# Leaving out TensorE's waits that an earlier wait already implies, in a two-layer preactivation kernel

## The chip, the cores and the metric

The kernel runs on the 8 cores of one Trainium2 chip. Each core works on 4 of the 32 images and no core talks to another. The metric is the device time of the slowest core, in microseconds (us), as the median of several runs. One more execution is profiled; rows and lines from it are what the argument below goes by. "L661" is line 661 of the kernel before.

## The reference, cut to what matters

The input x has the shape 32 x 64 x 128 x 128 in float32. There are two layers, both of the form x + f(normalize(x)).

```python
x = x + conv3x3(sign(gn(x)), sign(w0))                      # layer 0
h = einsum('oc,bchw->bohw', w_in, gn(x))                    # layer 1: 64 -> 256 channels
hf = rfft2(h in blocks of 8 x 8) * fft_params               # per channel and frequency
h = irfft2(hf)
h = conv2d(h, w_dw, 3x3 depthwise, 256 channels)
x1, x2 = split(h, 2, axis=1)
x = x + einsum('oc,bchw->bohw', w_out, gelu(x1) * x2)
```

`gn` normalizes over groups of two channels and all pixels of an image.

## The kernel before, in words

A core's 4 images are cut into 64 strips of 8 rows (`N` = 64 strips, 16 per image). After a start in which the first 19 convolutions of layer 0 are made ahead, one loop runs over steps t. In step t TensorE works on several strips at once, each at another stage. The order in which each engine goes through its part of a step is written out by hand, and the engines meet only at semaphores. For TensorE a step is, in this order:

1. `mix(t, 0)`: channel mix of the first half of strip t, spectra to `mixed_h` (L652).
2. `pixels(t-1, 0, 0)`: back from the spectrum to pixels, `filtered` to the PSUM bank `fresh` (L661).
3. `start_taps(t-3)`: six taps of the depthwise convolution for the first 128 channels, `band` to `sums` (L670).
4. `turn(t+1)`: transposes of x (L633).
5. `mix(t, 1)` and `pixels(t-1, 0, 1)`.
6. `spectrum`: the turned x to its spectrum, `turned` to `side` (L639).
7. `pixels(t-1, 1, 0)`, then `project(t-4)`: the output projection (L691), then `pixels(t-1, 1, 1)`.
8. `conv`: layer 0's convolution of a strip further on (L619, L623, L625), up to strip 63.

There are thus four calls of `pixels` per strip, numbered by q (half of the strip) and c (half of the channels). All four write the one bank `fresh`, so each must wait until ScalarE has copied the previous one into `plane` (L482, semaphore `kept`). The bank `side` is shared in turn by transposes, spectrum, projection and convolution; its users follow one another by the semaphore `side_free`. ScalarE (ACT) copies PSUM out: L451 the convolution, L455 the turned x, L465 and L467 the spectrum, L474 `mixed_h`, L482 `fresh`, L526 the projection. It also seeds the second half's sums (L504), makes one tap's product (L509) and the GELU (L514). In ScalarE's own order L509 stands after L467 and before the copy of `pixels(t-1, 1, 0)`. VectorE (DVE) adds the other taps (L835), GpSimd (POOL) scales the spectra (L365, semaphore `framed`) and does the sums at the end (L372, L378, L382, L386).

How a wait gets into TensorE's queue matters here. A matmul instruction carries one wait of its own. If two `wait_ge` calls stand ahead of it, the first one named is carried by the matmul, and the second becomes a semaphore instruction of its own, ahead of the matmul, with the line of that `wait_ge`. In the trace it is an `EVENT_SEMAPHORE` on `PEldq`, the sequencer of TensorE's weight loads. So in `pixels` the wait for `framed` is carried by the matmul, and the wait for `kept` is a separate instruction (L659).

Of the kernel before, what the change touches and what calls it, by code (L numbers as in the profile page):

```python
# [18 lines left out]
STRIPS = H // PS  # L19
# [12 lines left out]
BAND_RING = 2  # L32
# [3 lines left out]
STAT_LEAD, SIGN_LEAD, CONV_LEAD, STEP_LEAD = 36, 21, 19, 1  # L36
FIRST_CONVS = CONV_LEAD
# [68 lines left out]
def bank_uses():  # L106

    order = [(-1, name) for name in ("M0", "G", "M1", "T", "S0", "S1", "D")]
    for t in range(N + 4):
        work = side_work(t)  # L110
        for name, there in (("T", "step" in work), ("D", "step" in work), ("M", "mean" in work),
                            ("S0", "spread" in work), ("P", t >= 4), ("C", "conv" in work),
                            ("S1", "spread" in work)):
            if there:
                order.append((t, name))
    return {use: n + 1 for n, use in enumerate(order)}


USES = bank_uses()


def place(n):

    return divmod(n, STRIPS)


def preact_layers(nc, x, w0, w_in, w_dw, w_band, fft, w_out, square, pick, out):
    ctx = ExitStack()
    with ctx:
# [3 lines left out]
        def sem(name):  # L133
            return ctx.enter_context(nc.semaphore(name))
# [62 lines left out]
        band_in = [sem(f"band_in{k}") for k in range(BAND_RING)]  # L197
# [5 lines left out]
        side_free = sem("side_free")  # L203
# [7 lines left out]
        signed = sem("signed")  # L211
# [3 lines left out]
        framed = sem("framed")  # L215
# [27 lines left out]
        def strip_x(m):  # L243
            return X[:, (m // 2) % X_RING, PAIRS * (m % 2):PAIRS * (m % 2) + PAIRS, :]
# [8 lines left out]
        def x1_ready(eng, m):  # L253
            if m < FIRST_CONVS:
                eng.wait_ge(first_x1, m + 1)
            else:
                eng.wait_ge(x1_done, m - FIRST_CONVS + 1)
# [335 lines left out]
        def _(pe):  # L593
            def side_bank(use):
                pe.wait_ge(side_free, use - 1)
# [17 lines left out]
            def conv(bank, m):  # L613

                _, s = place(m)
                pe.wait_ge(signed, min(m // 2 + 1 + m % 2, STRIPS // 2 * (m // STRIPS + 1)))
                row = 1 + PAIRS * s
                for dx in range(3):
                    nc.tensor.matmul(bank, w_conv[:, 128 * dx:128 * dx + 128], signs[:, row:row + PAIRS, dx:dx + W],  # L619
                                     start=(dx == 0), stop=False)  # L620
                for dx in range(3):
                    of = w_conv[:, 384 + C * dx:384 + C * dx + C]
                    nc.tensor.matmul(bank[64:128], of[0:64], signs[0:64, row + 1:row + 1 + PAIRS, dx:dx + W],  # L623
                                     start=False, stop=(dx == 2))
                    last = nc.tensor.matmul(bank[0:64], of[64:128], signs[64:128, row - 1:row - 1 + PAIRS, dx:dx + W],  # L625
                                            start=False, stop=(dx == 2))
                return last

            def turn(n, use):
                side_bank(use)  # L630
                x1_ready(pe, n)
                for r in range(PAIRS):
                    last = nc.tensor.transpose(side[:, 128 * r:128 * r + 128], strip_x(n)[:, r, :], ident)  # L633
                last.then_inc(side_full, 1)
# [7 lines left out]

            def mix(n, q):
                u = 2 * n + q
                pe.wait_ge(side_free, USES[n - STEP_LEAD, "D"])
                if u - 1 < 2 * FIRST_FRAMES:
                    pe.wait_ge(framed, u)
                else:
                    pe.wait_ge(copied, u - 2 * FIRST_FRAMES)
                for i in range(2):  # L650
                    for p in range(2):
                        last = nc.tensor.matmul(mixed_h[:, p, i, :], spectra[64 * p:64 * p + 64, n % 2, 2 * q + i, :],  # L652
                                                w_in_sb[64 * p:64 * p + 64, :], start=True, stop=True)
                last.then_inc(mixed, 1)

            def pixels(n, q, c):
                u = 2 * n + q
                pe.wait_ge(framed, u + 1)
                pe.wait_ge(kept, 4 * n + 2 * q + c)  # L659
                for r in range(4):  # L660
                    last = nc.tensor.matmul(fresh[:, r, :], filtered[:, u % UNITS, 2 * (r % 2) + r // 2, HID * c:HID * c + HID],  # L661
                                            to_pixels, start=True, stop=True)
                last.then_inc(fresh_full, 1)

            def pe_taps(n, q, rows, columns):

                pe.wait_ge(band_in[n % BAND_RING], 192 * (n // BAND_RING + 1))
                for dx in range(columns):
                    for g in range(4):
                        last = nc.tensor.matmul(rows[QUAD * g:QUAD * g + QUAD], diagonals[0:3 * QUAD, 4 * dx + g, :],  # L670
                                                band[0:3 * QUAD, n % BAND_RING, g, 4 * q:4 * q + 4, dx:dx + W],
                                                start=(dx == 0), stop=(dx == columns - 1))
                return last

            def start_taps(n):
                if n == 0:
                    pe.wait_ge(first_x1, FIRST_CONVS)
                pe.wait_ge(tapped, taps_done(n - 1, 0))
                pe_taps(n, 0, sums[0][:, 0:4, :], PE_COLUMNS)
                pe_taps(n, 1, sums[0][:, 4:8, :], PE_COLUMNS).then_inc(started, 1)  # L680

            def last_taps(q):
                pe.wait_ge(copied, 2 * (N - FIRST_FRAMES))
                pe_taps(LAST, q, mixed_h[:, q].rearrange("p a (r w) -> p (a r) w", w=W), 3).then_inc(last_started, 1)
# [27 lines left out]
            def first_conv(m):  # L712
                pe.wait_ge(first_x1, max(m - 3, 0))
                conv(first_bank[m % 4], m).then_inc(first_full, 1)
# [3 lines left out]
            sums_mean(1, USES[-1, "M1"])  # L718
            first_conv(STRIPS - 1)
            turn(0, USES[-1, "T"])  # L720
            first_conv(STRIPS)
            own_mean(0, USES[-1, "S0"])
# [5 lines left out]
            for t in range(N + 4):  # L728
                work = side_work(t)
                if real(t):  # L730
                    mix(t, 0)
                if real(t - 1):
                    pixels(t - 1, 0, 0)
                if real(t - 3) and t - 3 < LAST:
                    start_taps(t - 3)
                if "step" in work:
                    turn(t + 1, USES[t, "T"])
                if real(t):
                    mix(t, 1)
                if real(t - 1):  # L740
                    pixels(t - 1, 0, 1)
# [6 lines left out]
                if real(t - 1):  # L748
                    pixels(t - 1, 1, 0)
# [4 lines left out]
                if "conv" in work:  # L754
                    side_bank(USES[t, "C"])
                    conv(side[:, :], work["conv"]).then_inc(side_full, 1)
# [200 lines left out]
```

## Time and profile before

| | before |
|---|---|
| median of 3 runs | 1005.18 us (1004.97 to 1005.22) |
| the profiled execution, own time | 1005.31 us |
| its slowest core (core 7), first to last instruction | 1003.5 us |
| TensorE matmuls busy | 910.1 us (91%) |
| TensorE weight loads busy | 527.8 us (53%) |
| VectorE busy | 852.9 us (85%) |
| GpSimd busy | 723.0 us (72%) |
| ScalarE busy | 688.9 us (69%) |
| semaphore instructions of L659 in TensorE's queue | 256 |

The span of a core is a little shorter than the execution's own time, since what lies before its first and after its last instruction isn't in it. Busy shares are means over a start, a long steady part and an end. The matmuls' ends are modelled, so a TensorE that shows as busy can still have small holes between groups; those are read from the starts.

### The profile page before, as it was taken

Reading aid. Unit: us, or ns where it says so; the run is one execution under the profiler, and the core shown is the slowest. Engines: PE = TensorE matmul, PEld = TensorE weight load, DVE = VectorE, ACT = ScalarE, POOL = GpSimd, SP = SyncE. Lnnn points to the kernel's source line nnn. Section 1 sums busy time; section 2 is a strip of 40 time slices with the busy share of each in tenths; the row PEclk is TensorE's granted clock in tenths of the full one; section 3 lists DMA queues with packets and bytes.
Section 4 is the critical chain, followed back from the end, with each engine's and each line's share of the span. In section 5 each row is a group of like instructions: output and inputs, shape, how many; then the busy total and the mean of one; then the engine's idle time right before and its main releaser. Section 6 shows DMA issues by size and latency. Waiting matters only on the chain.

```text
span 1003.5 us, 18586 instructions; the slowest of 8 cores (999.5 to 1003.5 us)
## 1 busy us (share of the span) xinstructions
PE 910.1 (91%) x6766; PEld 527.8 (53%) x6766; DVE 852.9 (85%) x762; ACT 688.9 (69%) x1018; POOL 723.0 (72%) x379
## 2 busy tenths in 40 slices
PE   0889999999999999999999999999999999999974
PEld 0246555555555555555555555555565555655531
DVE  0564898888889889888988988889999999999998
ACT  3736877777677776777767677776767676766652
POOL 0001678878887877887788787788788878888772
PEclk9999999999999999999999999999999999999996
DMA  9909468777777877566666666456556666575671
GB/s 200 208 2 205 113 142 179 172 156 159 158 152 161 191 164 163 134 154 141 140 152 143 144 147 149 116 131 145 123 133 139 141 137 155 129 167 132 144 167 41
DMA packets 123549, 146.22 MB, mean 146 GB/s; under 512 B 16500, under 2 KB 98628, under 8 KB 123460
## 3 DMA queue, kind: packets, MB, share of 16 engines
q1 hardware_dynamic: 123460, 145.04, 65.2%
q8 instruction: 55, 0.90, 0.4%
q14 instruction: 34, 0.28, 0.1%
HBM read 25.96 MB, written 16.78 MB: 43 GB/s over the span
## 4 chain that ended last, share of the span: by engine, by line
PE 72%; ACT 10%; issue 9%; DVE 6%; SPq 2%; DMA 1%; ACTq 0%; DVEq 0%
PE sums L670 21%; PE fresh L661 20%; PE mixed_h L652 13%; DVE sums L835 5%; PE side L639 4%; ACT plane L482 4%; ACT spectra L467 4%; PE side L633 3%; PE side L623 3%; PE side L619 3%; SPq L300 2%; PE sums L623 1%; PE sums L619 1%; DMA w_band_sb<-in_w_band 1%; ACT spectra L465 1%
## 5 line engine op out<-in xcount | busy, mean ns | idle before, releaser
L835 DVE SCALAR_TENSOR_TENSOR sums<-plane,w_dw_sb,sums 128x1024 f32<-128x1024 f32 (+1 forms) x516 | 638.8, 1273 | 90.9 <-ACT sums L504 82.9
L661 PE MATMUL fresh<-sq,filtered 128*128 128x128 f32 x2048 | 293.0, 286 | 34.3 <-ACT plane L482 34.3
L661 PEld LDWEIGHTS fresh<-sq,filtered 128*128 128x128 f32 x2048 | 247.8, 191 | 131.8 <-issue 125.0
L365 POOL TENSOR_TENSOR filtered<-copied_h,gains 128x1024 f32<-128x1024 f32 x122 | 289.2, 2370 | 4.2 <-PE fresh L661 2.5
L670 PE MATMUL sums<-band,diagonals 96*32 96x512 f32 x2016 | 231.1, 599 | 4.4 <-DVE gate L835 4.4
L382 POOL TENSOR_TENSOR X<-projected,X 128x512 f32<-128x512 f32 x63 | 81.2, 1289 | 158.8 <-ACT projected L526 158.8
L482 ACT COPY plane<-fresh 128x512 f32<-128x512 f32 x256 | 150.5, 588 | 64.0 <-PE fresh L661 59.8
L378 POOL TENSOR_TENSOR gate<-second,gate 128x1024 f32<-128x1024 f32 x63 | 148.5, 2358 | 10.0 <-ACT gate L514 0.8
L372 POOL TENSOR_TENSOR second<-product,second 128x1024 f32<-128x1024 f32 x63 | 150.5, 2389 | 4.9 <-DVE second L835 4.9
L652 PE MATMUL mixed_h<-w_in_sb,spectra 64*128 64x256 f32 x1024 | 145.2, 402 | 1.0 <-DVE filtered L810 1.0
L474 ACT COPY copied_h<-mixed_h 128x1024 f32<-128x1024 f32 x122 | 122.6, 1005 | 32.1 <-PE mixed_h L652 32.1
L670 PEld LDWEIGHTS sums<-band,diagonals 96*32 96x32 f32 x2016 | 59.0, 109 | 127.0 <-issue 114.8
L455 ACT COPY turned<-side 128x512 f32<-128x512 f32 x64 | 37.5, 586 | 106.9 <-PE side L633 106.9
L652 PEld LDWEIGHTS mixed_h<-w_in_sb,spectra 64*128 64x128 f32 x1024 | 88.2, 186 | 38.5 <-issue 29.5
L835 DVE SCALAR_TENSOR_TENSOR second<-plane,w_dw_sb,sums 128x1024 f32<-128x1024 f32 (+1 forms) x65 | 81.7, 1259 | 0.0
L386 POOL TENSOR_TENSOR X<-from_side,X 128x512 f32<-128x512 f32 x45 | 58.4, 1297 | 31.3 <-ACT from_side L451 31.3
L835 DVE SCALAR_TENSOR_TENSOR gate<-plane,w_dw_sb,sums 128x1024 f32<-128x1024 f32 x63 | 80.3, 1275 | 0.0
L504 ACT ACTIVATE sums<-plane,w_dw_sb 128x1024 f32<-128x1024 f32 x64 | 71.4, 1116 | 7.7 <-DVE second L835 7.7
L691 PE MATMUL side<-gate,w_out_sb 128*64 128x512 f32 x252 | 68.9, 625 | 6.2 <-POOL gate L378 4.3
L509 ACT ACTIVATE product<-plane,w_dw_sb 128x1024 f32<-128x1024 f32 x64 | 73.2, 1144 | 0.2 <-POOL second L372 0.2
L639 PE MATMUL side<-sq,turned 128*128 128x128 f32 x512 | 67.8, 275 | 0.2 <-ACT stat L431 0.2
L514 ACT ACTIVATE gate<-gate 128x1024 f32<-128x1024 f32 x63 | 65.9, 1046 | 0.0
(81 smaller groups left out, 682.2 us busy)
## 6 DMA issues: line engine op xcount, KB each, us to landing
band<-plane SPq DMA_DIRECT2D x768, 130.0 KB, 2.5
X<-in_x SPq DMA_DIRECT2D x64, 256.0 KB, 4.9
result<-X SPq DMA_DIRECT2D x126, 128.0 KB, 2.5
stat_x<-in_x SPq DMA_DIRECT2D x32, 256.0 KB, 5.4
filtered<-in_w SPq DMA_DIRECT2D x1, 288.0 KB, 8.4
sq<-in_square SPq DMA_DIRECT2D x1, 256.0 KB, 6.3
result<-X SPq DMA_DIRECT2D x4, 64.0 KB, 2.1
w_in_sb<-in_w_in SPq DMA_DIRECT2D x1, 128.0 KB
```

The source lines that it names most:

```text
L365: nc.gpsimd.tensor_tensor(filtered[:, u % UNITS, :, :], copied_h[:, u % 2, :, :], gains[:, :].unsqueeze(1).broadcast_to([128, 4, 2 * HID]) ...
L372: nc.gpsimd.tensor_tensor(second[:, :, :], product[:, :, :], second[:, :, :], ALU.add).then_inc(joined, 1)
L378: nc.gpsimd.tensor_tensor(g, flat(second[:, :, :]), g, ALU.mult).then_inc(gated, 1)
L382: nc.gpsimd.tensor_tensor(flat(strip_x(n)), projected[:, :], flat(strip_x(n)), ALU.add).then_inc(result_done, 1)
L474: nc.scalar.copy(copied_h[:, u % 2].rearrange("p a b -> p (a b)"), mixed_h[:, :, :, :].rearrange("p a b c -> p (a b c)")).then_inc(copied, 1)
L482: nc.scalar.copy(plane[:, c, top:top + 4, 1:W + 1], fresh[:, :, :]).then_inc(kept, 1)
L509: nc.scalar.activation(product[:, :, :], window(n, 1, ADDED_TAP, 0, PS), ACT.Copy, scale=w_dw_sb[:, 1, ADDED_TAP:ADDED_TAP + 1]).then_inc( ...
L639: last = nc.tensor.matmul(side[:, 128 * r:128 * r + 128], turned[:, r, :], to_spectrum, start=True, stop=True)
L652: last = nc.tensor.matmul(mixed_h[:, p, i, :], spectra[64 * p:64 * p + 64, n % 2, 2 * q + i, :], w_in_sb[64 * p:64 * p + 64, :], start=Tru ...
L661: last = nc.tensor.matmul(fresh[:, r, :], filtered[:, u % UNITS, 2 * (r % 2) + r // 2, HID * c:HID * c + HID], to_pixels, start=True, stop ...
L670: last = nc.tensor.matmul(rows[QUAD * g:QUAD * g + QUAD], diagonals[0:3 * QUAD, 4 * dx + g, :], band[0:3 * QUAD, n % BAND_RING, g, 4 * q:4 ...
L835: nc.vector.scalar_tensor_tensor(out=goes, in0=window(n, c, tap, row, rows), scalar=w_dw_sb[:, c, tap:tap + 1], in1=there, op0=ALU.mult, o ...
```

## The change

Six kinds of wait on TensorE are left out in the steady part, because an earlier wait of the same engine already covers what they wait for; nothing else changes, and the order of the matmuls is the same.

```diff
             def conv(bank, m):
-                pe.wait_ge(signed, min(m // 2 + 1 + m % 2, STRIPS // 2 * (m // STRIPS + 1)))
+                if m < FIRST_CONVS + 2:
+                    pe.wait_ge(signed, min(m // 2 + 1 + m % 2, STRIPS // 2 * (m // STRIPS + 1)))
...
             def turn(n, use):
                 side_bank(use)
-                x1_ready(pe, n)
+                if n < CONV_LEAD + 2:
+                    x1_ready(pe, n)
...
             def mix(n, q):
                 u = 2 * n + q
-                pe.wait_ge(side_free, USES[n - STEP_LEAD, "D"])
+                if q == 0:
+                    pe.wait_ge(side_free, USES[n - STEP_LEAD, "D"])
                 if u - 1 < 2 * FIRST_FRAMES:
                     pe.wait_ge(framed, u)
-                else:
+                elif q:
                     pe.wait_ge(copied, u - 2 * FIRST_FRAMES)
...
             def pixels(n, q, c):
                 u = 2 * n + q
-                pe.wait_ge(framed, u + 1)
+                if c == 0:
+                    pe.wait_ge(framed, u + 1)
                 pe.wait_ge(kept, 4 * n + 2 * q + c)
...
             def pe_taps(n, q, rows, columns):
-                pe.wait_ge(band_in[n % BAND_RING], 192 * (n // BAND_RING + 1))
+                if q == 0:
+                    pe.wait_ge(band_in[n % BAND_RING], 192 * (n // BAND_RING + 1))
```

Since only the second of two waits is a separate instruction, leaving out one of two removes a separate instruction each time, whichever of the two it was. The one that is left is then carried by the matmul. Per steady strip the separate instructions of `conv` (L616), `turn` (L257), `mix` (L649, twice) and `pixels` with c = 1 (L659, twice) go. In `pe_taps` with q = 1 the wait left out was carried by a matmul, and no instruction goes.

On TensorE, at the end of a step, from the spectrum to the projection and the last `pixels`: `turned` is the transposed x, `gate` the gated channels. Before:

```order
L639 MATMUL side<-sq,turned 128x128 x3
L661 MATMUL fresh<-sq,filtered 128x128 [waits kept,framed]
L661 MATMUL fresh<-sq,filtered 128x128 x3
L691 MATMUL side<-gate,w_out_sb 64x512 [waits gated,side_free]
L691 MATMUL side<-gate,w_out_sb 64x512
L661 MATMUL fresh<-sq,filtered 128x128 [waits kept,framed]
L661 MATMUL fresh<-sq,filtered 128x128 x3
L619 MATMUL side<-signs,w_conv 128x512 [waits signed,side_free]
```

The same place of the changed kernel, whose line numbers are higher (L643 is L639, L668 is L661, L699 is L691, L621 is L619):

```order
L643 MATMUL side<-sq,turned 128x128 x3
L668 MATMUL fresh<-sq,filtered 128x128 [waits kept,framed]
L668 MATMUL fresh<-sq,filtered 128x128 x3
L699 MATMUL side<-gate,w_out_sb 64x512 [waits gated,side_free]
L699 MATMUL side<-gate,w_out_sb 64x512
L668 MATMUL fresh<-sq,filtered 128x128 [waits kept]
L668 MATMUL fresh<-sq,filtered 128x128 x3
L621 MATMUL side<-signs,w_conv 128x512 [waits side_free]
```

Of two names in brackets the first is the separate instruction and the last the one that the matmul carries. Nothing has moved; the last `pixels` and the convolution have one name less, and `kept`, separate before, is now the matmul's own.

On TensorE in the middle of a step, from `mix(t, 1)` to the spectrum. Before:

```order
L652 MATMUL mixed_h<-w_in_sb,spectra 128x256 [waits copied,side_free]
L652 MATMUL mixed_h<-w_in_sb,spectra 128x256 x3
L661 MATMUL fresh<-sq,filtered 128x128 [waits kept,framed]
L661 MATMUL fresh<-sq,filtered 128x128 x3
L639 MATMUL side<-sq,turned 128x128 [waits side_free]
```

And changed (L658 is L652):

```order
L658 MATMUL mixed_h<-w_in_sb,spectra 128x256 [waits copied]
L658 MATMUL mixed_h<-w_in_sb,spectra 128x256 x3
L668 MATMUL fresh<-sq,filtered 128x128 [waits kept]
L668 MATMUL fresh<-sq,filtered 128x128 x3
L643 MATMUL side<-sq,turned 128x128 [waits side_free]
```

Here too two separate instructions are gone and the one wait that is left is the matmul's own.

## Rows read from the trace of the kernel before

**Rows 1.** Cores: span and mean granted clock of TensorE.

```profile
core 0: 999.5 us, clock 0.990
core 7: 1003.5 us, clock 0.991
```

**Rows 2.** The chain that ended last: start us, us, what; one strip, 517 to 532.3.

```profile
517.56 0.14 issue
517.69 1.13 PE fresh L661 x8
...
522.39 3.57 PE sums L670 x32
...
528.70 0.91 PE side L639 x8
...
529.89 0.67 ACT spectra L467
530.56 0.10 ACT product L509
530.66 0.83 issue
531.49 0.59 ACT plane L482
532.09 0.14 issue
532.22 0.35 PE fresh L661
```

**Rows 3.** TensorE's waits, 70 to 946: us in total, times, longest.

```profile
PE fresh L661 <- ACT plane L482: 32.0, 59, 1.6
```

**Rows 4.** Timeline 515.0 to 517.7: start us, us, engine, line, what.

```profile
515.36 0.67 ACT L467 ACTIVATE spectra<-side,rstd 128x504 f32<-128x504 f32 x1
516.09 0.20 PEld L691 LDWEIGHTS side<-gate,w_out_sb 128*64 128x64 f32 x4 [0.21 <-ACT spectra L467]
516.97 0.58 ACT L482 COPY plane<-fresh 128x512 f32<-128x512 f32 x1
517.43 0.60 ACT L526 COPY projected<-side 128x512 f32<-128x512 f32 x1
...
517.66 0.19 PEld L661 LDWEIGHTS fresh<-sq,filtered 128*128 128x128 f32 x1 [1.38 <-issue]
```

**Rows 5.** Timeline 62.1 to 62.42, the start, same columns.

```profile
62.20 0.16 ACT L431 COPY stat<-side 128x1 f32<-128x1 f32 x1 [2.98 <-PE side L599]
62.41 0.19 PEld L639 LDWEIGHTS side<-sq,turned 128*128 128x128 f32 x1 [0.33 <-ACT stat L431]
```

**Rows 6.** Timeline 505.1 to 505.4, same columns.

```profile
504.63 0.59 ACT L451 COPY from_side<-side 128x512 f32<-128x512 f32 x1 [0.83 <-PE side L625]
505.33 0.19 PEld L599 LDWEIGHTS side<-stat,sq 128*128 128x128 f32 x1 [1.23 <-issue]
```

**Rows 7.** Source lines, whole span: count, ns min/median/max, first to last start.

```profile
L659 PEldq EVENT_SEMAPHORE  x256: 51/51/51, 71.1 to 968.2; - x128
...
L616 PEldq EVENT_SEMAPHORE  x64: 51/51/51, 29.7 to 706.8; - x64
...
L649 PEldq EVENT_SEMAPHORE  x121: 51/51/51, 96.1 to 950.2; - x121
...
L257 PEldq EVENT_SEMAPHORE  x45: 51/51/51, 316.6 to 936.5; - x45
```

**Rows 8.** The same for three lines in windows of one strip.

```profile
L616 PEldq EVENT_SEMAPHORE  x1: 51/51/51, 517.7 to 517.7; - x1
L649 PEldq EVENT_SEMAPHORE  x1: 51/51/51, 524.8 to 524.8; - x1
L659 PEldq EVENT_SEMAPHORE  x1: 51/51/51, 525.3 to 525.3; - x1
```

**Rows 9.** Timelines of TensorE around two edges between groups.

```profile
518.43 0.39 PE L661 MATMUL fresh<-sq,filtered 128*128 128x128 f32 x2
518.66 0.38 PE L619 MATMUL side<-signs,w_conv 128*128 128x512 bf16 x1
...
513.79 0.39 PE L661 MATMUL fresh<-sq,filtered 128*128 128x128 f32 x2
514.01 0.28 PE L639 MATMUL side<-sq,turned 128*128 128x128 f32 x1
```

**Rows 10.** Busy us of the engines in one strip each, with PEclk.

```profile
517.69:532.22 14.53, 13.99 (x105) 8.15 (x106) 11.46 (x10) 10.71 (x16) 11.88 (x6) 1.00 0.56 130
840.43:853.54 13.11, 12.57 (x96) 7.69 (x97) 12.40 (x11) 9.09 (x14) 10.64 (x5) 1.00 0.61 142
```

**Rows 11.** The chain in the last 50 us.

```profile
959.77 1.13 ACT sums L504
...
972.38 1.13 ACT sums L504
```

**Rows 12.** The chain at the start.

```profile
66.27 1.24 DVE filtered L810
67.51 0.14 issue
67.64 1.13 PE mixed_h L652 x8
```

## The prediction

> **What bounds the kernel now.** I read the cores first, then the chain that ended last, then who TensorE waits for, and only then single rows. The cores lie between 999.5 and 1003.5 us with the same clock [rows 1], so one core stands for all. The busy shares (TensorE's matmuls 91%, VectorE 85%) don't say whether an instruction in TensorE's queue costs anything, so the chain matters. In the steady part it repeats strip by strip. The last `pixels` of a step starts at 517.69 and the next one at 532.22, so a strip takes 14.53 us. In between TensorE works without a hole that anything but itself explains, up to the end of the spectrum at 528.70 + 0.91 = 529.61. Then the chain goes over to ScalarE: L467, L509, the copy L482 of `pixels(1, 0)` to 532.09, a further 0.14 us, and TensorE again [rows 2]. The strip is thus one closed ring, 12 us on TensorE and some 2.6 on ScalarE and on the hand-overs, with one place where TensorE really waits. The waits confirm the place: 59 times between 70 and 946, `fresh` waits for the copy into `plane`, 32.0 us in all [rows 3]. After strip 63's convolution the ring is shorter, 13.11 us, without the convolution's part. The other engines have room in it: VectorE is busy 11.46 of 14.53 and 12.40 of 13.11 us, GpSimd 11.88 of 14.53, and TensorE's clock is 1.00 in both [rows 10]. Only in the last 50 us is VectorE the bound: its strips there follow every 972.38 - 959.77 = 12.61 us [rows 11]. So VectorE alone would allow 0.50 us less per strip than the shorter ring takes.
>
> **The change, part by part.** Per steady strip six separate semaphore instructions go, of 0.051 us each [rows 7]. What each is worth depends on whether TensorE's array is standing still while the sequencer deals with it.
>
> *Four or five of them are passed ahead of time.* `conv`'s separate wait runs at 517.7, its first matmul starts at 518.66. `mix(t, 1)`'s runs at 524.8 and that of `pixels(0, 1)` at 525.3, while the taps that began at 522.39 still fill the array to 525.96 [rows 8, 2, 9]. The sequencer is about 1 to 2 us ahead of the array there, and an instruction of 0.051 us out of such a lead costs nothing. The edges show the same. From the last matmul of `pixels` to the first of the next group it is 0.11 to 0.12 us, by starts, both where a separate wait stands between (L619) and where none does (L639). The pair of matmuls at 518.43 covers 0.39 and one takes 0.28, so the second starts at 518.54, and L619 at 518.66; likewise 513.90 and 514.01 for L639 [rows 9]. I cost `conv`, `turn`, both `mix` and `pixels(0, 1)` at nothing, and so too the carried wait of `pe_taps`. What hides them is the queue of matmuls ahead of the array. Where that cover is missing, each would cost up to 0.06 us, as worked out next.
>
> *One is at the place where TensorE waits.* In `pixels(1, 1)` the wait for `kept` is the separate instruction, and it is the one that ends last. The copy L482 ends at 516.97 + 0.58 = 517.55, and the first weight load starts at 517.66: 0.11 us. Another wait that goes by a separate instruction gives the same: L451 ends at 505.22, the load follows at 505.33, 0.11 us [rows 4, 6]. Where the wait that ends last is carried by the matmul it is shorter. For the projection the carried wait is `side_free`: L467 ends at 516.03, the load starts at 516.09, 0.06 us [rows 4]. For a spectrum in the start, with the same 128x128 weights as `pixels`, L431 ends at 62.36 and the load starts at 62.41, 0.05 us [rows 5]. After the change `kept` is carried by the matmul in `pixels(1, 1)`, so I expect 0.05 us in place of 0.11: 0.06 us less, which is the separate instruction's own 0.051 and its hand-over.
>
> The Trainium skill's page "Perfetto Trace Analysis", section "Per-engine timelines", has the mechanism. A TensorE instruction is pushed into a wait queue and the sequencer goes on to the next one, whereas after a sequencer-only instruction the next is fetched only when it has ended. By that alone the price is the instruction's 0.051 us, 59 x 0.051 = 3.0 us, against the 3.5 us of the rows. The rest of the text doesn't use it.
>
> *The sum.* All 59 waits of [rows 3] lie in the ring and none of the ring's other parts changes, so each gives its 0.06 us to the end: 59 x 0.06 = 3.54. In the start `mix(0, 1)` waits for VectorE's L810 by a separate instruction, on the chain, 0.14 us from end to first matmul as in the ring [rows 12]. It becomes a carried wait too: 0.06. That makes 60 places and 3.6 us. The profiled execution took 1005.31 us and would take 1001.7. The median of the three runs, 0.13 lower, goes to 1005.18 - 3.6 = **1001.6 us**.
>
> *The bounds of this price.* The rows have two decimals, so 0.06 may be 0.05 to 0.07: 3.0 to 4.2 us. Below, the carried wait could be as slow as the separate one at this place: nothing. Above, the load could start before the wait is over, so that only the matmul waits. The loads of one group follow each other at 0.11 us (as in the edges of [rows 9]), so that 0.11 more would be saved per strip.
>
> *What is late next.* With `pixels(1, 1)` 0.06 us earlier, `conv` behind it needs `side` free: it starts at 518.66, and the copy of the projection, L526, has left `side` free at 518.03 [rows 4, 9], 0.63 us before. Everything else in the ring is shifted with it. VectorE has 0.50 us of room in the shorter ring and more in the longer one, so 0.06 doesn't reach it. In the last 50 us VectorE is the bound, and it starts from a time that is earlier by the whole sum.
>
> **The rivals.**
>
> *Every separate instruction costs its time.* Then the six per strip are worth all they take. L659 stands 256 times, of which the half with c = 1 goes; of L616's 64 the 21 first ones stay, of L257's 45 the first two, and L649's 121 all go [rows 7]. That is 128 + 43 + 43 + 121 = 335, and 335 x 0.051 = 17.1 us, 988.1 us. For it speaks that TensorE is the busiest engine, and that all stand in its queue. Against it speaks that the separate waits run 1 us and more before the matmul behind them, and that both edges are alike [rows 8, 9]. Chance 0.03.
>
> *Weights are loaded ahead of the carried wait.* Then 59 x (0.06 + 0.11) + 0.06 = 10.1 us, 995.1 us. Against it: the carried waits at L639 and L691 that really waited show the load, too, only after the release [rows 4, 5]. The Trainium skill's "TensorE: Matmul & The Clock Gate", section "Step-by-step: what each phase is for", says that weight loads are pulled ahead of matmuls in flight; by that rule it would come out so, and the trace disagrees for a load that waits. Chance 0.03.
>
> *No gain.* Either the release of `kept` reaches the queue no sooner than the separate instruction at this place, or another wait turns up right behind it within 0.06 us. That gives 1005.2 us, and half of the effect would be 1003.4. For it: the shorter latency is seen for other semaphores and other matmuls, never for this pair. Against it: it is the same in two places so far apart as L639 and L691. Chance 0.12.
>
> *Slower.* A group whose only wait is now carried could lose the overlap of its first weight load with the matmuls before it, since the load can't be let through until the wait has been looked at. The places are `mix(t, 1)` and `pixels(0, 1)`, where the array is busy until the group starts. The price is one load pitch, 0.11 us, each: 2 x 0.11 - 0.06 = 0.16 us per strip, 59 times: + 9.4 us, 1014.6 us. It decides from 0.06 us lost per strip on. Against it: L639 has nothing but a carried wait today, and follows `pixels` at the 0.11 us of a full queue [rows 9]. Both groups had a carried wait before too. Chance 0.03.
>
> **How the numbers follow.** The forecast has 0.79, with a range of its own of 1000.9 to 1002.3 (4.2 to 3.0 us, each with 0.1 for the scatter of medians). The rivals have 0.03, 0.03, 0.12 and 0.03. A difference of under 0.2%, 2.0 us, is about what can't be told from no change; the forecast is 0.36%. Faster: 0.79 + 0.03 + 0.03 = 0.85. Same: 0.12. Slower: 0.03. The range goes from 1000.6 to 1003.3, the latter for a gain of half the size; outside lie the two large gains, the slower case and most of "no gain", together under 0.2.
>
> **What the changed kernel's profile would show.** The chain must still turn at the copy L482 and the last `pixels`, with the entry "issue" of 0.14 between them at 0.05 to 0.08, and strips of 14.47 and 13.05 us. The wait of `fresh` for the copy into `plane` must still be there 59 times before 946 us or so. The edges with no wait must be as before; if they became shorter, the first rival holds in part. Of L659's 256 separate instructions 128 must be left. The prediction is wrong if the ring keeps 14.53 us though `kept` is carried, or if a wait for `side` or for VectorE's taps takes over in it.

## The result and the profile after

The changed kernel takes 1000.84 us (median of 6 runs, 1000.38 to 1001.46), the kernel before 1005.59 us (6 runs). The ratio is 0.9952, with a 95% interval of 0.9939 to 0.9965: 4.8 us less, between 3.5 and 6.1. The forecast of 3.6 us lies inside that interval, at its lower end. In some executions of the kernels below the cores of one die run TensorE at a lower granted clock (0.82 to 0.91 on average for 0.99) and take longer; the ratios leave these out, the medians don't.

The cores first (span, mean granted clock of TensorE), the fastest and the slowest of the changed kernel:

```profile
core 4: 996.9 us, clock 0.990
core 6: 998.8 us, clock 0.991
```

In the profiled execution before, the eight spans have a mean of 1001.6 us and a maximum of 1003.5 [rows 1]; after, 998.0 and 998.8. So in this pair the mean core gained 3.6 us and the slowest one 4.7. More executions say the same: the mean core takes 998.1 us over the six of the changed kernel and 1001.9 over the 36 of the kernel before that went into the ratios of the experiments, 3.8 us less. The rest of the 4.8 is that the slowest core lies closer to the mean one. Why it does is taken up at the end of this section and in the account of the prediction.

The chain of the changed kernel over the same strip as in [rows 2] (start us, us, what):

```profile
514.21 0.59 ACT plane L482
514.80 0.04 issue
514.84 1.16 PE fresh L668 x8
...
519.57 3.57 PE sums L678 x32
...
525.88 0.91 PE side L643 x8
...
527.07 0.67 ACT spectra L467
...
528.67 0.59 ACT plane L482
529.27 0.04 issue
529.31 0.38 PE fresh L668
```

The ring is the same, piece by piece, and takes 529.31 - 514.84 = 14.47 us instead of 14.53. The only entries that differ are the two at the release: "issue" 0.04 for 0.14, and the eight matmuls behind it 1.16 for 1.13. The timeline shows why (start us, us, engine, line, what):

```profile
514.21 0.58 ACT L482 COPY plane<-fresh 128x512 f32<-128x512 f32 x1
...
514.84 0.19 PEld L668 LDWEIGHTS fresh<-sq,filtered 128*128 128x128 f32 x1 [1.32 <-ACT plane L482]
514.84 0.38 PE L668 MATMUL fresh<-sq,filtered 128*128 128x128 f32 x1 [0.43 <-ACT plane L482]
```

The weight load starts 0.05 us after the copy's end, at 514.79, where it took 0.11 before [rows 4]. The first matmul is recorded together with its load, no longer 0.03 behind it, but the ones after it keep their distance to the load. That is why "issue" fell by 0.10 and the ring by 0.06.

In the shorter ring after strip 63's convolution (13.11 us before [rows 10]) the copies of `pixels(1, 0)` follow each other like this:

```profile
848.61 0.59 ACT plane L482
...
861.66 0.59 ACT plane L482
```

That is 861.66 - 848.61 = 13.05 us, again 0.06 less. The place in the start that the prediction counted as the sixtieth, `mix(0, 1)` behind VectorE [rows 12], has become shorter too, with an "issue" of 0.04 for 0.14:

```profile
64.95 1.23 DVE filtered L818
66.19 0.04 issue
```

TensorE's waits between 70 and 946 us and the separate instructions that are left answer to [rows 3] and [rows 7]:

```profile
PE fresh L668 <- ACT plane L482: 26.4, 57, 1.5
```

```profile
L666 PEldq EVENT_SEMAPHORE  x128: 51/51/51, 69.7 to 961.6; - x128
```

The remaining 128 are those of `pixels` with c = 0.

Where the 3.6 us of a core lie, and where the rest of the slowest core's 4.7, is seen from the transposes, one group per strip. Core 7 before and after (count, ns of one, first and last start):

```profile
L633 PE MATMUL side<-sq,X x256: 272/273/331, 57.4 to 939.6; 128*128 128x128 f32 x128
```

```profile
L637 PE MATMUL side<-sq,X x256: 272/273/332, 55.0 to 933.8; 128*128 128x128 f32 x128
```

From the first strip's to the last strip's it is 882.2 us before and 878.8 after, 3.4 less; over the eight cores the mean of this stretch fell by 3.3. On core 6, 57 of the 63 gaps from one strip's transposes to the next are shorter by 0.05 to 0.07 us, one in the start by 0.09, four are unchanged, and one is 0.34 longer, where the taps waited for a DMA.

But core 7 also got to its first transposes 2.4 us sooner. On core 2 it is the other way round:

```profile
L633 PE MATMUL side<-sq,X x256: 272/273/332, 53.5 to 935.9; 128*128 128x128 f32 x128
```

```profile
L637 PE MATMUL side<-sq,X x256: 272/273/332, 55.2 to 933.6; 128*128 128x128 f32 x128
```

It began 1.7 us later after the change, and gained 4.0 between the marks. What sets a core's start shows in TensorE's wait for the first weights, in the kernel before on core 7 and on core 2 (us in total, times, longest):

```profile
PE side L599 <- DMA filtered<-in_w: 27.3, 1, 27.3
```

```profile
PE side L599 <- DMA filtered<-in_w: 24.2, 1, 24.2
```

Of the 3.9 us between the two cores' first transposes 3.1 are there already. None of the waits that were changed stands ahead of this one. In both profiled executions the slowest core is the one whose transposes began last (57.4 us before, 56.0 after), and the metric takes that one.

### The profile page after: what moved, and what is told of

Read it like the earlier page. It is cut to its first block, busy times and chain, and to the rows that moved or that the text cites. A ratio compares the mean times of both kernels' runs of the same rounds, so it can differ in the third digit from the quotient of the medians.

```text
span 998.8 us, 18247 instructions; the slowest of 8 cores (996.9 to 998.8 us)
## 1 busy us (share of the span) xinstructions
PE 911.9 (91%) x6766; PEld 527.6 (53%) x6766; DVE 852.9 (85%) x762; ACT 688.8 (69%) x1018; POOL 723.2 (72%) x379
## 4 chain that ended last, share of the span: by engine, by line
PE 73%; ACT 10%; issue 8%; DVE 4%; SPq 3%; DMA 1%; ACTq 0%; DVEq 0%
PE sums L678 21%; PE fresh L668 21%; PE mixed_h L658 13%; PE side L643 4%; ACT plane L482 4%; ACT spectra L467 4%; PE side L637 4%; PE side L625 3%; DVE sums L843 3%; PE side L621 3%; SPq L300 2%; PE sums L625 1%; PE sums L621 1%; DMA band<-plane 1%; SPq L281 1%
## 5 line engine op out<-in xcount | busy, mean ns | idle before, releaser
L668 PE MATMUL fresh<-sq,filtered 128*128 128x128 f32 x2048 | 294.7, 287 | 28.9 <-ACT plane L482 28.7
L668 PEld LDWEIGHTS fresh<-sq,filtered 128*128 128x128 f32 x2048 | 247.8, 191 | 128.1 <-ACT plane L482 81.2
L658 PE MATMUL mixed_h<-w_in_sb,spectra 64*128 64x256 f32 x1024 | 145.2, 402 | 0.9 <-DVE filtered L818 0.9
L658 PEld LDWEIGHTS mixed_h<-w_in_sb,spectra 64*128 64x128 f32 x1024 | 88.1, 186 | 38.4 <-issue 29.2
L699 PE MATMUL side<-gate,w_out_sb 128*64 128x512 f32 x252 | 68.9, 625 | 6.7 <-POOL gate L378 4.8
L509 ACT ACTIVATE product<-plane,w_dw_sb 128x1024 f32<-128x1024 f32 x64 | 73.2, 1144 | 0.2 <-POOL second L372 0.2
L643 PE MATMUL side<-sq,turned 128*128 128x128 f32 x512 | 67.8, 275 | 0.2 <-ACT stat L431 0.2
```

Of the source, the lines that this page charges most:

```text
L509: nc.scalar.activation(product[:, :, :], window(n, 1, ADDED_TAP, 0, PS), ACT.Copy, scale=w_dw_sb[:, 1, ADDED_TAP:ADDED_TAP + 1]).then_inc( ...
L643: last = nc.tensor.matmul(side[:, 128 * r:128 * r + 128], turned[:, r, :], to_spectrum, start=True, stop=True)
```

## The experiments

Each kernel was timed beside the kernel before on the same chip. "Ring" is the time from strip to strip in the stage with convolution.

| kernel | median us | ratio to before, 95% interval | ring us | from the copy's end to the weight load |
|---|---|---|---|---|
| the change | 1000.84 | 0.9952 (0.9939 to 0.9965) | 14.47 | 0.05 |
| one wait alone | 1001.88 | 0.9968 (0.9956 to 0.9979) | 14.47 | 0.05 |
| the five others | 1004.29 | 0.9989 (0.9979 to 0.9998) | 14.53 | 0.11 |
| order swapped | 1001.87 | 0.9965 (0.9952 to 0.9978) | 14.46 | 0.05 |
| third wait, one instruction | 1002.85 | 0.9977 (0.9967 to 0.9986) | 14.48 | 0.07 to 0.08 |
| fourth wait, two instructions | 1011.23 | 1.0057 (1.0045 to 1.0070) | 14.64 | 0.23 |

### One wait alone

```diff
             def pixels(n, q, c):
-                pe.wait_ge(framed, u + 1)
+                if not (q and c):
+                    pe.wait_ge(framed, u + 1)
                 pe.wait_ge(kept, 4 * n + 2 * q + c)
```

> The kernel before, with one edit: pixels(1, 1) no longer waits for framed, so kept is the wait that its first matmul carries. One separate instruction less per strip of the six. Theory of the place (only the wait that ends last costs): strips of 14.47 and 13.05 us, the first weight load 0.05 us after the copy L482, 3.6 us less than before, about 1002, as much as the whole change. Theory of the count (each separate instruction costs the same): one sixth of the measured 4.7 us, 0.8 us less, and strips of 14.52 us.

The ratio is 0.9968, 3.2 us less. The chain of this kernel:

```profile
514.50 0.59 ACT plane L482
515.09 0.04 issue
515.13 1.16 PE fresh L662 x8
...
529.60 1.16 PE fresh L662 x8
```

529.60 - 515.13 = 14.47 us. One of six instructions does what all six did to the ring. The mean core takes 998.3 us. The count theory's 0.8 us (a ratio of 0.9992) is outside the interval.

### The five others

```diff
# in the changed kernel
-                if c == 0:
+                if c == 0 or q:
                     pe.wait_ge(framed, u + 1)
```

> The changed kernel with pixels(1, 1), and pixels(1, 1) alone, as before: framed carried, kept separate. Five of the six separate instructions per strip stay out. Place: strips of 14.53 and 13.11 us as before, the load 0.11 us after the copy, no difference from before beyond 0.3 us. Count: five sixths of 4.7 us, 3.9 us less, strips of about 14.48 us. If the difference between the measured 4.7 us and my 3.6 us comes from the other five, 1.1 us less than before.

```profile
515.87 0.59 ACT plane L482
516.46 0.14 issue
516.59 1.13 PE fresh L668 x8
...
530.40 0.59 ACT plane L482
530.99 0.14 issue
531.12 0.35 PE fresh L668
```

The ring is that of before, 531.12 - 516.59 = 14.53 us, the release takes its 0.14 again, and between 70 and 946 us `fresh` waits for the copy 59 times and 32.0 us in all, to the digit what [rows 3] had. The time is lower by 1.1 us all the same, with an interval that just leaves out zero (0.2 to 2.1 us), and the mean core by 0.6 (1001.3 for 1001.9). The steady strips don't hold it: from the first transposes to the last the mean of the eight cores is 882.3 us, for 882.2 before. The start holds 0.09 of it, since `mix(0, 1)` has lost its separate wait in this kernel too. The other 0.5 stays open.

### Swapped, none removed

```diff
             def pixels(n, q, c):
+                if q and c:
+                    pe.wait_ge(kept, 4 * n + 2 * q + c)
+                    pe.wait_ge(framed, u + 1)
+                else:
+                    pe.wait_ge(framed, u + 1)
+                    pe.wait_ge(kept, 4 * n + 2 * q + c)
-                pe.wait_ge(framed, u + 1)
-                pe.wait_ge(kept, 4 * n + 2 * q + c)
```

> The kernel before, with the two waits of pixels(1, 1) in the other order: kept first, so that the matmul carries it, framed second, as the separate instruction. The number of instructions is that of before. Place: the separate one now waits for something long done and is passed ahead of time, strips of 14.47 and 13.05 us, 3.6 us less than before. Count: no difference from before, strips of 14.53 us.

```profile
515.49 0.59 ACT plane L482
516.08 0.04 issue
516.13 1.16 PE fresh L665 x8
...
530.59 0.71 PE fresh L665 x4
```

530.59 - 516.13 = 14.46 us and 3.5 us less, with as many instructions in the queue as before. The gain is in which of two waits the matmul carries, and no instruction has to go for it.

### The cost taken twice, first attempt

```diff
                 pe.wait_ge(framed, u + 1)
                 pe.wait_ge(kept, 4 * n + 2 * q + c)
+                if q and c and u >= 2 * FIRST_FRAMES:
+                    pe.wait_ge(copied, u - 2 * FIRST_FRAMES + 1)
```

> The kernel before, with one more separate wait in pixels(1, 1), behind that for kept, for a copy that ended a step ago. The suspected cost is taken twice: place, 0.05 to 0.06 us more from the copy L482 to the load (0.16 to 0.17 us), strips of 14.59 us, 57 places, 3 to 3.5 us more than before. If the 0.06 us were the latency of the semaphore's arrival and not the sequencer's time for an instruction, no change here, 14.53 us.

It got faster, by 2.3 us, against both theories. Of three waits the matmul carries the first, and the other two became one separate instruction with two waits: L659 stands 195 times instead of 256, L661 has the other 61, and no instruction was added. The experiment had not doubled anything. Its separate instructions for `pixels(1, 1)` (L661; ns min/median/max) and the load behind one of them:

```profile
L661 PEldq EVENT_SEMAPHORE  x61: 1343/1499/1732, 116.4 to 963.3; - x61
```

```profile
146.30 0.58 ACT L482 COPY plane<-fresh 128x512 f32<-128x512 f32 x1
...
146.95 0.19 PEld L663 LDWEIGHTS fresh<-sq,filtered 128*128 128x128 f32 x1 [1.33 <-issue]
```

The instruction is now recorded from some 1.5 us before the release to the release itself. The load follows the copy's end by 0.07 us. That it starts early because one of its two waits is already fulfilled, and that the 0.051 us of an instruction with one wait are spent ahead of time by this, is my reading and not shown. The trace shows the long record and the shorter hand-over, not what the sequencer does inside.

### The cost taken twice, second attempt

```diff
                 pe.wait_ge(framed, u + 1)
+                if q and c and u >= 2 * FIRST_FRAMES:
+                    pe.wait_ge(copied, u - 2 * FIRST_FRAMES + 1)
                 pe.wait_ge(kept, 4 * n + 2 * q + c)
+                if q and c and u >= 2 * FIRST_FRAMES:
+                    pe.wait_ge(mixed, u + 1)
```

> The run before this one did not take the cost twice: its two later waits came out as one instruction with two waits, no instruction was added, and strips were 14.48 us, 0.05 shorter. Here four waits stand in pixels(1, 1), and what comes out is: separate instruction with kept alone, a second separate instruction with two waits long fulfilled, and the matmul with framed. One instruction more per strip than before, behind the wait that ends last. Place: 0.16 to 0.19 us from the end of the copy L482 to the first weight load in place of 0.11, strips of 14.58 to 14.61 us, 3 to 4.5 us more than before. If what counts is not the number of instructions behind the release but that a two-wait instruction starts early: no more than 14.53 us.

```profile
L661 PEldq EVENT_SEMAPHORE  x1: 51/51/51, 520.5 to 520.5; - x1
L663 PEldq EVENT_SEMAPHORE  x1: 51/51/51, 520.6 to 520.6; - x1
```

```profile
519.85 0.59 ACT plane L482
520.44 0.25 issue
520.69 1.13 PE fresh L665 x8
...
534.49 0.59 ACT plane L482
535.09 0.25 issue
```

One added wait stands ahead of `kept` and one behind it. Over the whole run L661, which is `kept`'s line here, stands 256 times as before, always with 0.051 us, and L663 another 61 times. So `kept` kept an instruction of its own, and a second one stands behind it, between release and load. "Issue" is 0.25 us instead of 0.14, and the ring (534.49 - 519.85) 14.64. The second one costs 0.11 us, more than the 0.06 of the first one and more than its own 0.051. Over 57 strips that is 6.3 us; measured are 5.7, with an interval of 4.5 to 7.0. My expectation had the sign and was too small: 0.05 to 0.08 us per strip and 3 to 4.5 in all. Why the second instruction costs more than the first one stays open.

The Trainium skill's page "Perfetto Trace Analysis", section "Per-engine timelines", says that after a sequencer-only instruction the next one is fetched only when it is done, and that a TensorE instruction waits in a queue of its own while the sequencer goes on. The trace agrees in its sign: the load follows the release by 0.05 us where the matmul carries the wait, by 0.11 behind one separate instruction and by 0.23 behind two. The profiled length of the instruction, 0.051, isn't its price: 0.06 for one and 0.11 for another behind it.

### Taking away the place where TensorE waits

If the cost counts only where TensorE stands still, it must vanish when that wait does. ScalarE's product L509 stands ahead of the copy of `pixels(1, 0)`, and the ring goes through it for no reason of data. Two kernels move it, on top of the changed waits.

```diff
# ScalarE's step, first kernel
-                if real(t - 3):
-                    multiply(t - 3)
                 if real(t - 1):
                     keep_pixels(t - 1, 1, 0)
+                if real(t - 3):
+                    multiply(t - 3)
                 if real(t - 4) and t - 4 < LAST:
                     keep_projection(t - 4)
# second kernel: multiply(t - 3) behind keep_projection(t - 4) instead
```

> The changed kernel with one edit on ScalarE: the product L509 moved from ahead of the copy of pixels(1, 0) to just behind it. Theory: the ring goes through L509 only because it stands ahead of that copy, which could start when its pixels end, some 0.8 us sooner. But L509 now stands ahead of the projection's copy L526, and the next convolution waits for that copy: about 14.2 us per strip with convolution, and about 12.6 us (VectorE's bound) without. About 984 us. If the ring is held by something else (VectorE's taps, the filtered spectra), no gain, 1001 us.

> The same with the product L509 moved further, behind the projection's copy L526 and ahead of the copy of pixels(1, 1). Theory: ring without L509, 13.7 us per strip with convolution (VectorE needs some 13.3), 12.6 us without. About 962 us. If ScalarE's later work (the copy of pixels(1, 1), seed L504) now comes too late for VectorE, the gain is less, 975 to 1000 us.

They take 981.37 us (0.9758, interval 0.9743 to 0.9772) and 976.83 us (0.9714, 0.9700 to 0.9727), where I had expected about 984 and about 962. The first has strips of 14.16 us, and in them the convolution waits for the projection's copy, as expected (timeline, same columns as above):

```profile
521.90 0.57 ACT L526 COPY projected<-side 128x512 f32<-128x512 f32 x1
...
522.53 0.11 PEld L621 LDWEIGHTS side<-signs,w_conv 128*128 128x128 bf16 x2 [0.21 <-ACT projected L526]
```

The second has 13.97 us, not 13.7: what holds it now is TensorE alone. Its chain over the place of the old wait:

```profile
513.67 1.01 PE fresh L668 x8
514.68 0.01 issue
514.69 1.08 PE side L699 x4
515.77 1.09 PE fresh L668 x8
```

I had priced the ring without ScalarE's L509 but not asked whether TensorE's own groups, put end to end, were longer than that. They are, by 0.3 us, and over some 45 strips that is most of the 15 us by which I was too low.

### The waits of before, without the place

```diff
# TensorE as in the kernel before, six separate instructions per strip more
# ScalarE as in the second kernel above
```

> All of TensorE's waits as in the kernel before, the six separate instructions per strip included, but with ScalarE's product L509 behind the projection's copy, as in the run that gave 976.8 us. There TensorE waits for nothing in a strip with convolution, and its sequencer runs ahead of it. Place: the same separate wait of pixels(1, 1) now costs nothing, strips of 13.97 us as with the changed waits, 977.1 us (0.3 more, from the first five strips, where the copy is still waited for). If a separate instruction costs its 0.06 us wherever it stands, 14.03 us per strip and 980.4 us.

976.87 us, against 976.83 for the same kernel with the changed waits (timed on another chip; the ratios to before are 0.9710 and 0.9714). In the chain (the waits' 256 separate instructions of L659 are all there):

```profile
L659 PEldq EVENT_SEMAPHORE  x256: 51/51/51, 69.0 to 939.4; - x128
```

```profile
528.87 0.01 issue
528.88 1.08 PE side L691 x4
529.96 0.31 PE fresh L661
```

No hand-over is left ahead of the last `pixels`, and with it nearly all of the effect is gone. The medians differ by 0.04 us, the mean cores by 0.4 (973.9 and 973.4), where 3.6 were at stake; 0.2 of the 0.4 lie in the gaps between the first four strips after the start, where TensorE still waits. If a separate instruction cost 0.06 us wherever it stands, this would be 980.4.

### The best version

```diff
+                if real(t - 3) and "conv" not in work:
+                    multiply(t - 3)      # behind keep_pixels(t - 1, 1, 0)
...
+                if real(t - 3) and "conv" in work:
+                    multiply(t - 3)      # behind keep_projection(t - 4)
```

> The changed waits, and L509 behind the projection's copy in strips with convolution, but directly behind the copy of pixels(1, 0) in the last stage without it. There the first order gave strips of 12.74 us, because the copy of pixels(1, 1) came late for the next step's first pixels, and the second one 12.62 us. Theory: 13.97 us and 12.62 us, some 2 us less, about 975 us. If VectorE's bound of 12.61 is already what holds both, no difference, 976.8 us.

974.53 us, a ratio of 0.9686 to before (0.9672 to 0.9699): 3.1% less than before, and 2.6% less than the changed kernel's 1000.84. Against the kernel with L509 always behind the projection's copy the choice in the last stage gains 2.3 us: from one strip's transposes to the next, at 780 us, it is 12.61 us (782.33 to 794.94) instead of 12.73 (782.42 to 795.15).

## Why the prediction was right, and where it was off

*The ring and its one wait.* Right: the chain after has the same pieces, and only the release is shorter. That the order of the two waits makes it so, and not the number of instructions, is what the swapped order shows.

*Five of six instructions cost nothing.* Right for the steady strips: the five others alone leave the ring at 14.53 us. That their run is 1.1 us lower than before is not explained by the ring, and only 0.09 of it by the start.

*The sixth is worth 0.06 us, 59 times.* Right in size: 0.05 us to the load after 0.11, rings of 14.47 after 14.53. The wait is listed 57 times, not 59. Those missing are two strips in which TensorE also works on a group's mean, at 220 and some 455 us; they waited only 0.2 us before. At 220 us the copy ends at 220.06 and the load starts at 220.11, so the release still holds it; only some 0.1 us is left between the matmuls there, and it isn't listed as a wait. The sum of 3.6 us is what the mean core gained: 3.6 in the profiled pair, 3.8 over all executions.

*What was to show it.* I had put "issue" at 0.05 to 0.08; it is 0.04. I had taken the change of the load for that of the first matmul, which moved 0.03 further. The matmul rows behind it give that back.

*The median.* The term that was missed is the start. The slowest core is the core whose first loads came last, and I took its gain to be that of a core in the ring. 4.8 us were measured. The strips and the start's own wait give 3.6, and the mean core gained 3.8; the rest is the spread among the cores, which was 4.0 us in the profile before and 1.9 after. One wait alone and the swapped order have the same ring as the change and nearly the same mean core (998.3 and 998.2 us for 998.1), but gained 3.2 and 3.5 us by the slowest one. So the further 1 us isn't in the ring. That it is nothing but the scatter of the starts was not shown. It put the time at 1000.84, just below my own range of 1000.9 to 1002.3 and 0.2 us inside the wider one; which core starts late is luck, and so is that the wider range still held it.

*The rivals.* "Every separate instruction costs" falls with the swapped order and with the waits of before at 976.87 us (its count of 335 is three short, as three of L647 in the start go too). "Weights are loaded ahead" falls with the load at 514.84, 0.05 after the copy's end, at a ring of 14.47: the pull-ahead of weight loads, which the Trainium skill's page "TensorE: Matmul & The Clock Gate" describes in its section "Step-by-step: what each phase is for", doesn't show here for a load that must wait. "Slower" falls with the edges: from the first tap to the first spectrum matmul, past `mix(t, 1)` and `pixels(0, 1)`, it is 6.31 us after (519.57 to 525.88) as before [rows 2]. "No gain" falls with the result and with the swapped order.

## What to carry to other kernels

Look for the one wait that ends last in the ring that the chain turns in, and let the waiting instruction itself carry it: name it first, so that the long-fulfilled ones become the separate instructions. The semaphore instructions elsewhere in this queue, which runs ahead of the array, cost nothing that the steady strips show, five per strip on an engine that is 91% busy. And before polishing a hand-over of 0.06 us, ask what the ring goes through only because of an engine's written order: here one call moved was worth 24 us (1000.84 to 976.83), five times the whole change. Before pricing such a move, put the groups of each engine end to end, too: the next bound was TensorE's own work, and it took 15 of the 39 us that I had expected.

## What the runs showed of the hardware that was not expected

- A separate semaphore instruction behind the release costs 0.06 us when it is the only one, and a second one behind it 0.11 more, though each is recorded with 0.051.
- One separate instruction with two waits, one of them fulfilled early, is recorded with lengths of 1.3 to 1.7 us and hands over in 0.07 us, where one with a single wait is recorded with 0.051 and takes 0.11. Adding a wait made the kernel 2.3 us faster.
- The first matmul behind a carried wait is recorded at the start of its weight load, behind a separate one 0.03 us later. The group of eight ends 1.16 us behind its first load in both cases.
